# Output stage of an attention and gated-cell kernel: output bias moved to GpSimd, sums from PSUM, residual additions split five to three

**Profile.** One profiled execution on the slowest core, in us unless ns is written; L12 is line 12 of the kernel. 1 busy time (PEld: TensorE's weight loads), 2 busy tenths in 40 slices (PEclk: granted clock), 3 DMA queues, 4 the chain that ended last, 5 costly groups with the idle time before them and its releaser, 6 DMA issues.

```text
span 812.4 us, 21274 instructions; the slowest of 8 cores (803.8 to 812.4 us)
## 1 busy us (share of the span) xinstructions
PE 749.5 (92%) x8327; PEld 471.8 (58%) x8327; DVE 541.1 (67%) x1249; ACT 464.3 (57%) x947; POOL 381.6 (47%) x371
## 2 busy tenths in 40 slices
PE   8997798899999999989999999999999889999991
PEld 3453454455555556545555554555555489999990
DVE  5889767667885977598688859765554524443447
ACT  3735466556665767677667767766765552322223
POOL 5148347755783864587477738743332320000002
PEclk9998799999999999999999999999999999999997
DMA  8754556663666466657747465545874310300002
GB/s 261 237 142 134 156 147 183 179 203 105 213 178 188 124 183 193 183 155 223 226 116 229 123 205 139 170 113 156 279 198 97 131 66 21 125 2 3 3 2 104
DMA packets 74659, 119.73 MB, mean 147 GB/s; under 512 B 26176, under 2 KB 37440, under 8 KB 72512
## 3 DMA queue, kind: packets, MB, share of 16 engines
q1 hardware_dynamic: 67072, 110.10, 45.0%
q10 hardware_dynamic: 7488, 8.27, 4.1%
HBM read 75.28 MB, written 14.74 MB: 111 GB/s over the span
## 4 chain that ended last, share of the span: by engine, by line
PE 60%; DVE 14%; issue 7%; ACT 6%; DMA 5%; POOL 5%; SPq 2%; ACTq 2%; DVEq 0%; POOLq 0%
PE ps L853 47%; PE ps L1019 4%; DVE xt L1537 3%; PE ps L999 3%; SPq L718 2%; PE ps L970 2%; ACTq L1222 2%; POOL pt L1403 2%; PE ps L964 2%; POOL xt L1386 1%; DVE kstage L1556 1%; DVE unmaxed L1583 1%; ACT p L1204 1%; DMA moments<-moments_dram 1%; ACT pt L1201 1%
## 5 line engine op out<-in xcount | busy, mean ns | idle before, releaser
L1403 POOL TENSOR_TENSOR pt<-p,pt 128x512 f16<-128x512 f32 (+7 forms) x256 | 212.2, 835 | 224.8 <-ACT p L1204 224.0
L853 PE MATMUL ps<-xn,w_in 128*128 128x512 f16 (+1 forms) x1152 | 211.4, 329 | 2.6 <-DVE v L1561 2.2
L853 PE MATMUL ps<-w_in,xn 128*128 128x512 f16 x768 | 186.4, 381 | 1.0 <-POOL xn L1396 1.0
L1201 ACT ACTIVATE pt<-ps,exp_scale 128x512 f16<-128x512 f32 (+7 forms) x256 | 128.2, 501 | 65.0 <-PE ps L1001 58.8
L1204 ACT ACTIVATE p<-ps,exp_scale 128x512 f32<-128x512 f32 (+7 forms) x256 | 129.3, 505 | 8.9 <-POOL pt L1403 8.8
L853 PEld LDWEIGHTS ps<-xn,w_in 128*128 128x128 f16 x1152 | 88.0, 98 | 76.4 <-issue 9.3
L1587 DVE CUSTOM_DVE_ANT_0 unmaxed<-ps,mask_q,mx_from 128x512 bf16<-128x512 f32 x128 | 93.4, 748 | 46.0 <-PE ps L970 44.0
L1019 PEld LDWEIGHTS ps<-v,pt 128*128 128x128 f16 x2048 | 92.5, 98 | 50.2 <-issue 7.1
L853 PEld LDWEIGHTS ps<-w_in,xn 128*128 128x128 f16 x768 | 73.0, 98 | 76.3 <-issue 2.2
L1019 PE MATMUL ps<-v,pt 128*128 128x65 f16 x2048 | 105.0, 193 | 4.2 <-POOL pt L1403 2.9
L1181 ACT ACTIVATE v<-ps 128x512 f16<-128x512 f32 x64 | 39.4, 616 | 80.1 <-issue 59.3
(11 more groups left out here) (141 smaller groups left out, 1003.0 us busy)
## 6 DMA issues: line engine op xcount, KB each, us to landing
ks<-kstage SPq DMA_DIRECT2D x264, 64.0 KB, 2.1
piece<-in_w_ff SPq DMA_DIRECT2D x64, 256.0 KB, 4.6
xt<-in_x_t SPq DMA_DIRECT2D x26, 512.0 KB, 4.8
xs<-in_x_nat SPq DMA_DIRECT2D x24, 512.0 KB, 5.7
ff_dram<-piece_parts SPq DMA_DIRECT2D x32, 256.0 KB, 4.4
ks<-kstage ACTq DMA_DIRECT2D x120, 64.0 KB, 2.2
moments<-moments_dram SPq DMA_DIRECT2D x7, 1024.0 KB, 7.6
pt<-in_x_nat SPq DMA_DIRECT2D x8, 512.0 KB, 10.0
```

The costliest lines, as they stand in the source:

```text
L853: last = nc.tensor.matmul(out, lhs(x, e), rhs(y, e), start=start and e == 0 and k == 0, stop=stop and e == EC - 1 and k == len(PASSES) - 1 ...
L1201: nc.scalar.activation(pt_v[:, u, 0, :, u * OWN:NQ], bank, ACT.Exp, scale=exp_scale[:, 0:1])
L1403: nc.gpsimd.tensor_tensor(pt_v[:, u, 1, :, u * OWN:NQ], p32[:, count % 2, :, 0:NQ - u * OWN], pt_v[:, u, 0, :, u * OWN:NQ], ALU.subtract). ...
```

**Timings so far.**

| | us |
|---|---|
| median of 3 runs | 814.57 |
| the profiled execution, slowest core (core 4) | 812.4 |
| spans of the eight cores | 803.8 to 812.4 |
| granted TensorE clock, mean of each core | 0.980 to 0.986 |
| PE busy | 749.5 (92%) |
| DVE busy | 541.1 (67%) |
| ACT busy | 464.3 (57%) |
| POOL busy | 381.6 (47%) |
| POOL residual addition, line 1418, 4 of them | 1.504 mean |
| DVE sum into `pre`, line 1719, from `xt`, 4 of them | 1.022 mean |
| DVE sum into `pre`, line 1719, from `ks`, 4 of them | 1.242 mean |
| DVE residual addition, line 1713, 4 of them | 0.735 mean |
| ACT tanh, line 1297, 8 of them | 0.629 mean |

**Reference program.**

```python
def step(c, xt):
    ft = sigmoid(xt @ wf.T + c @ uf.T + bf)
    it = sigmoid(xt @ wi.T + c @ ui.T + bi)
    gt = tanh(xt @ wc.T + c @ uc.T + bc)
    return ft * c + it * gt, None
c_final, _ = lax.scan(step, c0, x)                     # 8 steps
h = tanh(einsum('tbi,oi->tbo', x, wo) + c_final @ uo.T + bo)
...
x = x + attention(layernorm(x), key, value, ...)       # query is 8 x 1024 x 512
x = x + cell(layernorm(x), wf, uf, bf, ..., wo, uo, bo, in_c)
```

**Patch.** The bias is added to `zx[b]` in place by GpSimd, in a new stage `output_bias` that has its place behind each step of the gates. ScalarE's copy of `output_x` applies the scale `ff_inv`, and now waits for it. The row `state` and the buffers `pre` and `h_out` are gone; VectorE reads the bank of `output_c` for each of the eight sums, and sum and tanh are made in place in `zx[b]`. A new stage `residual` has GpSimd add for b = 0, 1, 2, 4, 6 and VectorE for b = 3, 5, 7; it comes five outputs later in the timeline.

```diff
+RESIDUAL_BY_GPSIMD, RESIDUAL_LATER = (0, 1, 2, 4, 6), 5
...
+        add("output_bias", t)
     add("output_c")
     for b in range(B):
         add("output", b)
+        if b >= RESIDUAL_LATER:
+            add("residual", b - RESIDUAL_LATER)
+    for b in range(B - RESIDUAL_LATER, B):
+        add("residual", b)
...
             def output(b):
-                sp.wait_ge(out_done[b % 2], b // 2 + 1)
+                by = [i for i in range(B) if (i in RESIDUAL_BY_GPSIMD) == (b in RESIDUAL_BY_GPSIMD)]
+                sp.wait_ge(out_done[0 if b in RESIDUAL_BY_GPSIMD else 1], by.index(b) + 1)
                 sp.dma_start(a["out"][b], x1_all[:, b]).then_inc(out_stored, 16)
...
-                nc.scalar.activation(zx[b], work(use), ACT.Copy).then_inc(zx_done, 1)
+                act.wait_ge(ff_scaled, 1)
+                nc.scalar.activation(zx[b], work(use), ACT.Copy, scale=ff_inv[:, 0:1]).then_inc(zx_done, 1)
 
             def output(b):
                 act.wait_ge(pre_done, b + 1)
-                if b >= 2:
-                    act.wait_ge(out_done[b % 2], b // 2)
-                nc.scalar.activation(h_out[:, b % 2], pre[:, b % 2], ACT.Tanh).then_inc(h_done, 1)
+                nc.scalar.activation(zx[b], zx[b], ACT.Tanh).then_inc(h_done, 1)
...
-            def output(b):
-
-                if b % 2:
+            def output_bias(b):
+                pool.wait_ge(bo_loaded, 16)
+                pool.wait_ge(zx_done, b + 1)
+                nc.gpsimd.tensor_tensor(zx[b], zx[b], bo_row, ALU.add).then_inc(bias_done, 1)
+
+            def residual(b):
+                if b not in RESIDUAL_BY_GPSIMD:
                     return
                 pool.wait_ge(x1_loaded, 16)
                 pool.wait_ge(h_done, b + 1)
-                nc.gpsimd.tensor_tensor(x1_all[:, b], x1_all[:, b], h_out[:, b % 2], ALU.add).then_inc(out_done[0], 1)
+                nc.gpsimd.tensor_tensor(x1_all[:, b], x1_all[:, b], zx[b], ALU.add).then_inc(out_done[0], 1)
...
-            def output_c():
-                use = USE["output_c",]
-                filled(use)
-                dve.wait_ge(bo_loaded, 16)
-                nc.vector.scalar_tensor_tensor(state, work(use), ff_inv[:, 0:1], bo_row, ALU.mult, ALU.add
-                                               ).then_inc(state_done, 1)
-                dve.wait_ge(state_done, 1)
-
-            def add_residual(b):
-
+            def output(b):
+                filled(USE["output_c",])
+                dve.wait_ge(bias_done, b + 1)
+                nc.vector.scalar_tensor_tensor(zx[b], work(USE["output_c",]), ff_inv[:, 0:1], zx[b], ALU.mult, ALU.add
+                                               ).then_inc(pre_done, 1)
+
+            def residual(b):
+                if b in RESIDUAL_BY_GPSIMD:
+                    return
                 dve.wait_ge(x1_loaded, 16)
                 dve.wait_ge(h_done, b + 1)
-                nc.vector.tensor_tensor(x1_all[:, b], x1_all[:, b], h_out[:, b % 2], ALU.add).then_inc(out_done[1], 1)
-
-            def output(b):
-                dve.wait_ge(zx_done, b + 1)
-                if b >= 2:
-                    dve.wait_ge(h_done, b - 1)
-                nc.vector.scalar_tensor_tensor(pre[:, b % 2], zx[b], ff_inv[:, 0:1], state, ALU.mult, ALU.add
-                                               ).then_inc(pre_done, 1)
-                if b and b % 2 == 0:
-                    add_residual(b - 1)
-                if b == B - 1:
-                    add_residual(b)
+                nc.vector.tensor_tensor(x1_all[:, b], x1_all[:, b], zx[b], ALU.add).then_inc(out_done[1], 1)
```

More of the change, by code:

```diff
@@ L533, in build @@
         c = xs[:, (2 * GATES + 3) * NQ:(2 * GATES + 3 + EC) * NQ].rearrange("p (e q) -> p e q", e=EC)
-        bo_row, state = piece[:, 0:E], piece[:, E:2 * E]
-        pre = spare[1][:, 0:2 * E].rearrange("p (s e) -> p s e", s=2)
-        h_out = spare[1][:, 2 * E:4 * E].rearrange("p (s e) -> p s e", s=2)
+        bo_row = piece[:, 0:E]
         ps = ctx.enter_context(nc.psum_tensor("ps", [P, 8, E], F32))
@@ L569, in build @@
         z_ready, gates_done, c_done, zx_done = sem("z_ready"), sem("gates_done"), sem("c_done"), sem("zx_done")
-        state_done, pre_done, h_done = sem("state_done"), sem("pre_done"), sem("h_done")
+        bias_done, pre_done, h_done = sem("bias_done"), sem("pre_done"), sem("h_done")
         out_done, out_stored = slots("out_done"), sem("out_stored")
@@ L812, in _ @@
                  "heads_norm": heads_norm, "x1_store": x1_store,
-                 "x2_store": x2_store, "load_ff": load_ff, "load_x2": load_x2, "output": output})
+                 "x2_store": x2_store, "load_ff": load_ff, "load_x2": load_x2, "residual": output})
             sp.wait_ge(out_stored, 16 * B)
@@ L1423, in _ @@
                  "token_moments": token_moments_, "center": center, "remainder": remainder, "scores": scores,
-                 "ln2_stats": ln2_stats, "output": output})
+                 "ln2_stats": ln2_stats, "output_bias": output_bias, "residual": residual})
         @block.vector
@@ L1734, in _ @@
                  "piece_top": piece_top, "piece_reduce": piece_reduce, "piece_turn": piece_turn, "piece_scale": piece_scale,
-                 "piece_low": piece_low, "state_start": state_start, "gate_c": gate_c, "output_c": output_c, "output": output})
+                 "piece_low": piece_low, "state_start": state_start, "gate_c": gate_c, "output": output, "residual": residual})
 def masks(core):
```

**Outcome.** New time over old: 0.9974, so close to no change.

The changed kernel takes 812.68 us (median of 20 runs, 808.74 to 816.39) against 815.13 us before (median of 20 runs). The ratio is 0.9974 with a 95% interval of 0.9962 to 0.9987: faster by about 2.1 us (1.1 to 3.1 us), well inside 1%. Three of the runs before (857.94, 886.36 and 908.09 us) fell into a slower state of the chip, in which the cores of one die or of both show a lower granted clock; the ratio leaves such runs out. The profiled execution's slowest core, core 1, has a span of 811.3 us.

The account below looks back on a forecast made before the run. A serial tail on VectorE was taken to bound the kernel's end, and TensorE the gates. 814.57 us less 3.3 us at the end plus 1.5 us in the gates gave 812.8 us, between 810.0 and 815.5.

Parts of the forecast that it names:

- a gain of 3.3 us at the end: Serial VectorE tail after the last output product: 3.6 us saved by earlier additions, less 0.3 us for stores close together.
- sums from PSUM are not held up: Tail: VectorE's eight sums reading PSUM run beside GpSimd additions at 0.75 us each, from 796.83 to 802.8 us.
- the last residual addition would end 9.4 us after the start of the sums: Tail: VectorE's three SBUF-only additions fall in the gaps between GpSimd's five, the last ending at about 806.2 us.
- the stores would give back 0.3 us: End of the kernel: the last stores come close together, which takes 0.3 us off the 3.6 us saved.
- the bias additions would cost TensorE 1.5 us: Gates, from 682.5 us: seven GpSimd bias additions run at once for 9 to 11 us; TensorE loses about 1.5 us.
- 2.5 us had been reckoned: Gates: VectorE's chains fall about 2.5 us behind if each two-input operation waits for one GpSimd addition.
- the slack of 0.7 us: Gates, step concerned: VectorE's last chain ends at 696.84 us and TensorE needs it at 697.55 us.
- The split of five to three: Tail: GpSimd makes five residual additions at 1.26 to 1.50 us, VectorE three at 0.7 to 0.9 us.

**Why the prediction came out right in the total and wrong in two of its terms.**

**The cause.** The kernel became about 2.1 us faster (ratio 0.9974, 0.9962 to 0.9987) because the eight sums at the end now read their common operand from PSUM. In these traces VectorE operations with two SBUF operands and GpSimd additions hold each other up; the sums that read one operand from PSUM are not held. When the sums were made to read an SBUF copy of the same bank, and nothing else was changed, they went from 0.74 us to 1.00 to 1.50 us each, and the time from VectorE's first operation at the end to the end of the span ("the end" below; means over eight cores) went from 13.55 to 16.51 us, more than the 15.59 us of the kernel before. Of these 2.96 us the copy itself is 0.72; it stands where the kernel before made its shared row in 0.75 us, which the change also saves. Two things took part of the gain back: the stores behind the additions (1.44 us), and the bias additions in the gates (0.33 us).

The Trainium skill, page "SBUF — State Buffer", section "Who interferes with whom", says that a VectorE instruction with two SBUF inputs contends with a GpSimd instruction that reads SBUF, and one with at most one SBUF input outside the two-port modes does not. This case's traces agree on both, with the 0.74 us against 1.00 to 1.50 us above.

**The predicted total was 812.8 us, measured 812.68 us.** Its two terms were a gain of 3.3 us at the end and a loss of 1.5 us in the gates. Measured on all eight cores they are 2.04 us and 0.33 us. That the total came out so close is luck: two errors of 1.2 us cancelled. 1.8 us net was forecast; the two measured terms give 1.71 us, inside the measured 1.1 to 3.1 us.

**That sums from PSUM are not held up** was taken from one operation of 0.75 us inside a GpSimd addition of 2.35 us, and was right: the eight took 5.4 us, 0.66 us from one start to the next (each lasts 0.74 us, and the next starts before it ends), a little better than the 0.75 us assumed.

**That the last residual addition would end 9.4 us after the start of the sums** (806.2 less 796.8 us) came out at 9.49 us, but not as described. VectorE's three additions were to fall in the gaps between GpSimd's and end last. In fact they ran through in 1.9 us, and GpSimd's fourth addition was held for 1.76 us (3.03 us instead of 1.27); GpSimd ended last. With GpSimd's two late additions given to VectorE as well, all additions were done after 8.37 us, and the end took 11.23 us.

**That the stores would give back 0.3 us**, a term for which the prediction named no row, is the step that failed. They gave back 1.44 us (4.06 us instead of 2.62 us behind the last addition). Results 5 and 7 were ready early but were stored by number, behind 4 and 6, which GpSimd finished late: with the stores in the order of readiness 0.74 us came back. Another 0.82 us was in no term of the sum: an instruction transfer of 8 KB fell among the last stores, and the last store's packets finished late. With 48 more fulfilled waits in GpSimd's program the transfer came earlier, and with both mended the end took 11.99 us instead of 13.55. (The waits delayed six of the seven bias additions by 0.77 us, and the gates lost 0.62 us more by it.)

**That the bias additions would cost TensorE 1.5 us** was right in kind and too large. They stood in one row of seven for 9.4 us, and held VectorE's gate operations, 0.23 to 0.29 us long, at 1.2 us each, those with one tensor operand too, which the prediction had left out. But only five of the chains' operations and two longer ones met them, and VectorE, which had been idle for more than half of this stretch before the change (4.73 us busy of 10), then ran its next three chains without a pause. The last one ended 0.98 us late (698.30 us, against 696.84 us shifted by the 0.48 us between the two executions) where 2.5 us had been reckoned; the slack of 0.7 us took most of it. With each bias addition held back until VectorE had no gate operations to do, the 0.33 us vanished. With the row 0.77 us later, the loss was 0.95 us in place of 0.33: once the slack is used up, a further delay goes through almost whole.

**The split of five to three** was counted as part of the gain. It is a loss: with the old split and place, and sums from PSUM, the end took 12.20 us, 1.35 us less than in the changed kernel. The additions themselves ended 0.23 us later there; the loss lies in the stores behind them, and with the old split no instruction transfer falls among these.

**What to carry to other kernels.**

When GpSimd and VectorE share a stretch, sort their operations by operands first: a VectorE operation with one operand in PSUM ran beside GpSimd here (0.74 us), one with two SBUF tensors took turns with it (1.00 to 1.50 us), and so did float32 operations with a single SBUF tensor. So GpSimd's share should end where VectorE's SBUF-only operations begin. A last addition that ends earlier is worth only what the stores behind it leave: look at who is ready when, in which order the stores wait, and whether an instruction transfer lies among them. A delay that meets an idle engine was mostly absorbed here (0.98 us in VectorE's chains, 0.33 us in TensorE), but only up to its slack; reckon it against the idle time of the whole stretch, not operation by operation.

**What the runs showed of the hardware that was not expected.**

- VectorE's row of three SBUF additions (802.91 to 804.79 us) did not let GpSimd in between, although GpSimd's addition shows a start at 802.88 us. Against the bias additions the two took turns instead, one VectorE operation for each GpSimd addition of 1.26 us. Why the order differs was not tried.
- An instruction transfer of 8 KB on queue q14 can prolong the last store: 0.82 us in the mean over eight cores. Where it falls depends on the program and on how soon the end comes: 2.5 to 2.6 us before the end of the span in the kernel as changed (33 transfers in the span), but 1.0 to 1.8 us behind it with the old split and with GpSimd's share cut to three (32 in the span), behind the last store. With the 48 waits the last one starts some 47 us before the end. So the length of an engine's program can move the end by 0.8 us without any work changed; how few instructions do it was not tried.
- A float32 operation with one tensor operand is held as well: the normalising operation took 1.48 us beside a bias addition, 0.55 us with the additions spread out.
